# An attention layer's output projection as three half-precision products of split operands, in an audio tower kernel

## Chip, cores and metric

The kernel runs on one core of a Trainium2 chip. The metric is the device time of one execution in microseconds (us), lower is better. Before the change the median of 3 runs is 470.28 us (469.56 to 471.12).

## What is computed

One layer of an audio tower on 16 clips, each of which becomes 128 tokens of 256 features:

```python
h = tok(x)                                # conv + projection: (16, 128, 256)
h = h + attn(layernorm(h))                # latent attention, 16 heads of 16
h = h + ffn(layernorm(h))                 # 8 experts, each takes its 512 best tokens

# the end of attn:
att = softmax(scores)                     # causal
y = einsum('bhqk,bhkd->bhqd', att, v)
y = y.transpose(0, 2, 1, 3).reshape(b, t, c)
return y @ Wc                             # Wc: (256, 256), the output projection
```

All inputs and outputs are float32. The experts choose tokens by their router scores, so the features that reach the router have to be nearly exact.

## The kernel before

The five engines each run a program of their own, written out in order by hand; semaphores tie them together. An engine takes its instructions in the order of its program, so a wait holds back all that stands behind it. Engine names in the profile: PE is TensorE (PEld its weight loads), DVE VectorE, ACT ScalarE, POOL GpSimd, SP the queue that issues DMAs. The stages are a prologue (convolution, effective weights), 16 attention steps, a drain with the router, a search for the 512 best tokens of each expert, and 8 experts with an indirect gather and scatter.

Nearly all large products are **split**: an operand in float32 is held as two float16 halves, `high = f16(s*x)` and `low = f16(s*x - high)`, and the product is high x high + high x low + low x high. `split_terms` (L474) lists these three products for each of the two blocks of 128 contraction rows, six matmuls in all. `project` (L476) uses it for the q, k and v projections with the weights `wqkv`, and takes them against `xT`, whose high part ACT writes (`high_xT`, L1194) and whose low part DVE writes (`low_xT`, L760). The output projection is the exception: `out_proj` (L561) multiplies float32 `ynT` with float32 `wc`, one `matmul` call for each of the two blocks.

A **step** b of the attention stage works on three clips at once: the scores of clip b, the front (normalised input, q, k, v) of clip n = b + 1, and the tail (values, division, output projection) of clip o = b - 1. Clip o's path in it is:

- PE `values(o)` (L542) in two halves, into the PSUM bank `tail`.
- DVE `divide(o)` (L832) writes `yn`.
- PE `yn_t(o)` (L554) transposes it back into columns 0 to 255 of `tail`.
- ACT `save_ynT(o)` (L1242) copies this to `ynT` in SBUF.
- PE `out_proj(o)` writes columns 256 to 511 of `tail`.
- DVE `add_attention(o)` (L841) adds it to the residual `resid`; it signals `h2_ready`, which the DMA of the result and the next `values` wait for.

The order around it, per engine, in a step with front and tail:

- PE: `scores_for_max(b, 0)` (L514), `xhat_t(n)` (L467), `scores_for_max(b, 1)`, `values(o, 0)`, `qk(n)`, `v(n)`, `max_t(b)` (L525), `values(o, 1)`, `scores_t(b)` for both halves (L529), `yn_t(o)`, `qk_t(n)` (L493), `out_proj(o)`; then the next step's `scores_for_max`.
- DVE: `high_p(o)` (L807), `low_xT(n)`, `row_max(b)` for both halves (L813), `split_max(b)`, `rope(n)`, `divide(o)`, `split_qk(n)`, `low_v(n)`, `norm1`, `stats`, `save_qkT(n)` (L799), `add_attention(o)`; then the next step's `high_p`.
- ACT: `high_xT(n)`, `save_qk(n)`, `save_mT(b)`, `high_v(n)`, `high_q(n)`, `exp_high(b)` (L1230), `exp(b, 0)`, `save_ynT(o)`, `save_kT(n)`, `exp(b, 1)` (L1236).
- POOL: `low_p(b, 0)` and `low_p(b, 1)` (L367; the instruction is at L372).

Step 0 has no tail. Step 14 is followed by step 15, which has no front: there DVE runs `early_roots()` (L845, some 20 small operations) ahead of `add_attention(14)`. After step 15 stands the drain: on PE `values(15)`, `yn_t(15)`, `x2_t(0, 0)` (L567), `out_proj(15)`, `x2_t(1, 1)` and the router; on DVE `high_p(15)`, `low_p(15, 1)`, `divide(15)`, `norm2(0, 0)`, `norm2(1, 1)` (L765 is the line of the instruction), `add_attention(15)`.

The weights `wc` arrive with the load `later`. The router's weights come with the same load and are split once, between step 0 and step 1: ACT at L1328 writes the high part, DVE at L970 the low part. Between these steps PE only waits for the load (`ld_later`).

Of the kernel before, what the change touches and what calls it, by code (L numbers as in the profile page):

```python
# [22 lines left out]
F16 = mybir.dt.float16  # L23
# [3 lines left out]
ALU = mybir.AluOpType  # L27
ACT = mybir.ActivationFunctionType
AX = mybir.AxisListType

P = 128
NB, T, C = 16, 128, 256
# [12 lines left out]
FT, CT, ST = FF // P, C // P, CAP // P  # L45
# [16 lines left out]
WSCALE = 64.0  # L62
# [12 lines left out]
def at(base, n):  # L75

    return max(base + n, 0) if isinstance(base, int) else base + n if n else base


def build(nc, a, out, table):  # L80
    with ExitStack() as ctx:  # L81
        def sb(name, shape, dt=F32):
            return ctx.enter_context(nc.sbuf_tensor(name, shape, dt))

        def sem(name):
            return ctx.enter_context(nc.semaphore(name))
# [6 lines left out]
        tail = ctx.enter_context(nc.psum_tensor("tail", [P, 512], F32))  # L93
# [18 lines left out]
        wc = later[:, 0:CT * C].rearrange("p (k c) -> p k c", k=CT)  # L112
# [40 lines left out]
        lift = sb("lift", [P, 1])  # L153
        rden = sb("rden", [P, H])
        yn = sb("yn", [P, H, DH])
        ynT = sb("ynT", [P, CT, P])
        x2 = [sb(f"x2_{i}", [P, 2, C]) for i in range(2)]
        x2T = [sb(f"x2T{i}", [P, 2, 2, CT, P], F16) for i in range(2)]
        wr_parts = sb("wr_parts", [P, 2, CT, E], F16)
# [66 lines left out]
        ld_later = sem("ld_later")  # L226
# [52 lines left out]
        yn_ready = sem("yn_ready")  # L279
        ynT_ready = sem("ynT_ready")  # L280
        ynT_saved = sem("ynT_saved")
        attn_ready = sem("attn_ready")
        h2_ready = sem("h2_ready")
        x2_ready = sem("x2_ready")
# [91 lines left out]
        def flat(t):  # L376
            return t.rearrange("p a b -> p (a b)")
# [45 lines left out]
        def _(pe):  # L423
            mm, tr = pe.matmul, pe.transpose
# [49 lines left out]
            split_terms = [(i, j, k) for i, j in ((0, 0), (0, 1), (1, 0)) for k in range(CT)]  # L474
# [84 lines left out]
                x.then_inc(ynT_ready, 1)  # L559

            def out_proj(b):  # L561
                pe.wait_ge(ynT_saved, at(b, 1))
                for k in range(CT):
                    x = mm(tail[:, C:2 * C], ynT[:, k, :], wc[:, k, :], start=k == 0, stop=k == CT - 1)  # L564
                x.then_inc(attn_ready, 1)

            def x2_t(g, p):  # L567
# [16 lines left out]
            def step(b, p, has_front=True, has_tail=True, has_conv=False):  # L584
                n, o = at(b, 1), at(b, -1)
                scores_for_max(b, p, 0)
                if has_front:
                    xhat_t(n)
                scores_for_max(b, p, 1)
                if has_tail:  # L590
                    values(o, 1 - p, 0)
                if has_front:
                    qk(n)
                if has_front:
                    v(n)
                if has_conv:
                    conv(PAIRS - 1)
                max_t(b)
                if has_tail:
                    values(o, 1 - p, 1)  # L600
                scores_t(b, p, 0)
                scores_t(b, p, 1)
                if has_tail:
                    yn_t(o)
                if has_front:
                    qk_t(n)
                if has_tail:
                    out_proj(o)
# [11 lines left out]
            pe.wait_ge(h_saved, PAIRS - 1)  # L620
            pe.wait_ge(pick_ready, 1)
            step(0, 0, has_tail=False, has_conv=True)
            pe.wait_ge(ld_later, 16)
            step(1, 1)
            with pe.Fori(2, NB - 3, 2) as b:
                step(b, 0)
# [21 lines left out]
            for i in range(ROUNDS):  # L648
                for b in range(NB):
                    if b in (0, FIRST):  # L650
                        pe.wait_ge(s_cmp, 2 * i + (1 if b == 0 else 2))
                    x = mm(front[:, 0:CANDS * E], ones_bf[:, :], flat(reach[:, b, :, :]), start=b == 0, stop=b == NB - 1)  # L652
# [79 lines left out]
        def _(ve):  # L732
            tt, ts, cp = ve.tensor_tensor, ve.tensor_scalar, ve.tensor_copy
# [3 lines left out]
            def feat(b):  # L737
                return resid[:, bass.ds(b, 1), :].rearrange("p a c -> p (a c)")
# [21 lines left out]
            def low_xT(b):  # L760
                ve.wait_ge(xT_hi, at(b, 1))
                tt(flat(xT[:, 1, :, :]), front[:, 0:C], flat(xT[:, 0, :, :]), ALU.subtract).then_inc(xT_lo, 1)
# [5 lines left out]
            def norm1(b):  # L768
                ve.wait_ge(xhatT_ready, b)
                normalise(b, xhat[:, :]).then_inc(xhat_ready, 1)  # L770
# [23 lines left out]
            def low_v(b, p):  # L794
                ve.wait_ge(v_hi, at(b, 1))
                tt(vv[p][:, 1, :, 0:DH], v_ps[:, 0:C].rearrange("p (h d) -> p h d", d=DH), vv[p][:, 0, :, 0:DH],
                   ALU.subtract).then_inc(v_lo, 1)
# [9 lines left out]
            def high_p(b):  # L807

                ve.wait_ge(exp_done[1], at(b, 1))
                ve.wait_ge(pv_done[1], b)  # L810
                cp(ph[:, 0, H // 2:, :], pT[:, H // 2:, :]).then_inc(p_hi[1], 1)

            def row_max(b, half):  # L813
                ve.wait_ge(S_ready[half], at(b, 1))
                if not half:
                    ve.wait_ge(mst_ready, b)
                    ve.wait_ge(qT_saved, at(2 * b, 2))
                ve.tensor_reduce(negmax[:, 8 * half:8 * half + 8],  # L818
                                 ring[half][:, :].rearrange("q (h k) -> q h k", h=8), AX.X, ALU.max,
                                 negate=True).then_inc(row_maxed[half], 1)  # L820

            def split_max(b):
                ve.wait_ge(row_maxed[0], at(b, 1))
                ve.wait_ge(row_maxed[1], at(b, 1))
                ve.wait_ge(mT_ready, b)
                both = negmax.unsqueeze(1).to_broadcast([P, 2, H])
                cp(mst[:, :].rearrange("q (s c) -> q s c", s=2)[:, :, 0:H], both).then_inc(s_mhi, 1)
                ve.wait_ge(s_mhi, at(b, 1))
                tt(mst[:, :].rearrange("q (s c) -> q s c", s=2)[:, :, H:2 * H], both,
                   mst[:, :].rearrange("q (s c) -> q s c", s=2)[:, :, 0:H], ALU.subtract).then_inc(mst_ready, 1)  # L830

            def divide(b):  # L832
# [5 lines left out]
                tt(yn[:, :, :], y[:, :, 0:DH], rden[:, :].unsqueeze(2).to_broadcast([P, H, DH]),  # L838
                   ALU.mult).then_inc(yn_ready, 1)

            def add_attention(b):  # L841
                ve.wait_ge(attn_ready, at(b, 1))
                tt(feat(b), tail[:, C:2 * C], feat(b), ALU.add).then_inc(h2_ready, 1)  # L843

            def early_roots():  # L845

# [4 lines left out]
            def step(b, p, has_front=True, has_tail=True, has_next=True, has_stats=True, has_conv=False,  # L851
                     has_root=False):
                n, o = at(b, 1), at(b, -1)
                if has_tail:
                    high_p(o)
                if has_front:
                    low_xT(n)
                row_max(b, 0)
                row_max(b, 1)
                split_max(b)  # L860
                if has_front:
                    rope(n)
                if has_tail:
                    divide(o)
                if has_front:
                    split_qk(n)
                    low_v(n, 1 - p)
                if has_root:
                    ve.wait_ge(first_root, ROOT_OPS)
                if has_next:  # L870
                    norm1(at(b, 2))
                if has_conv:
                    conv_stats(5)
                    conv_stats(6)
                    conv_stats(7)
                    ve.wait_ge(s_stats, NB)
                    aggregate(range(EARLY, NB), first_stats, 2)
                if has_stats:
                    stats(at(b, -2), s_stats2)
                if not has_front:  # L880
                    early_roots()
                if has_front:
                    save_qkT(n, 1 - p)
                if has_tail:
                    add_attention(o)

            def expert_bias(e, p):
# [78 lines left out]
            conv_stats(3)  # L966
            conv_stats(4)
            step(0, 0, has_tail=False, has_stats=False, has_conv=True)
            ve.wait_ge(wr_hi, 1)
            ve.scalar_tensor_tensor(wr_parts[:, 1, :, :], wr[:, :, :], WSCALE, wr_parts[:, 0, :, :],  # L970
                                    ALU.mult, ALU.subtract).then_inc(wr_lo, 1)
# [8 lines left out]
            def norm2(g, p):  # L980
                ve.wait_ge(x2T_ready, at(g, -1))
                normalise(2 * g, x2[p][:, 0, :])
                normalise(at(2 * g, 1), x2[p][:, 1, :]).then_inc(x2_ready, 1)
# [9 lines left out]
            divide(NB - 1)  # L993
            norm2(0, 0)
            norm2(1, 1)
            add_attention(NB - 1)
            stats(NB - 1, s_stats2)

# [191 lines left out]
        def _(sc):  # L1190
            def copy(dst, src):
                return sc.activation(dst, src, ACT.Copy)  # L1192
# [49 lines left out]
            def save_ynT(b):  # L1242
                sc.wait_ge(ynT_ready, at(b, 1))
                sc.wait_ge(attn_ready, b)
                copy(flat(ynT[:, :, :]), tail[:, 0:C]).then_inc(ynT_saved, 1)

            def high_x2T(g, p):
                sc.wait_ge(x2T_ready, at(g, 1))
# [76 lines left out]
            high_v(0, 0)  # L1325
            step(0, 0, has_tail=False, has_conv=True)
            sc.wait_ge(ld_later, 16)
            sc.activation(wr_parts[:, 0, :, :], wr[:, :, :], ACT.Copy, scale=WSCALE).then_inc(wr_hi, 1)  # L1328
            step(1, 1)
            with sc.Fori(2, NB - 3, 2) as b:  # L1330
# [206 lines left out]
```

## Time and profile before

| what | value |
|---|---|
| median of 3 runs | 470.28 us |
| the profiled execution's own time | 471.62 us |
| its span, first to last instruction | 469.8 us |
| busy: PE, DVE, ACT, POOL | 386.1, 347.8, 238.0, 209.0 us |
| mean granted TensorE clock | 0.892 |
| attention steps 1 to 14 | about 44 to 189 us of the span |
| step 15, drain and router | about 189 to 224 us |

The profile comes from one execution. In the page's table of 40 slices PE is busy 9 tenths or more in most slices of the attention stage, and DVE 8; the granted clock is full there and about half in the search for the tokens. A line such as L564 is a line of the kernel; copies by ACT and the subtraction of `low_p` go through helpers, so they carry the helper's line (L1192, L372) and are told apart by the names of what they write. A matmul's duration includes its way through the array, so matmuls in a row overlap: the distance of their starts, not the duration, is what each occupies. In a row of the timeline that merges several instructions (x4, x6) the second number runs from the first start to the last end.

### The profile page before, as it was taken

How to read it: one execution, taken by the hardware profiler on the slowest of the kernel's cores; microseconds unless marked ns; L12 is line 12 of the kernel's file. 1: busy time of each engine (PE TensorE's matmuls, PEld its weight loads, DVE VectorE, ACT ScalarE, POOL GpSimd, SP SyncE). 2: the span in 40 equal slices, each digit the busy share in tenths (PEclk: the TensorE clock that was granted, in tenths of full speed). 3: DMA queues.
4: the chain of work that ended last, by engine and by line, in shares of the span. 5: the costliest groups of instructions: out<-in, count | busy, mean ns of one | idle time of the engine just before them, and what ended most of it. 6: DMA issues, size and time to landing. Idle time of an engine off the chain costs nothing. (4 is left out here: it accounts for less than half of the span.)

```text
span 469.8 us, 11188 instructions
## 1 busy us (share of the span) xinstructions
PE 386.1 (82%) x4188; PEld 255.6 (54%) x4188; DVE 347.8 (74%) x788; ACT 238.0 (51%) x381; POOL 209.0 (44%) x159
## 2 busy tenths in 40 slices
PE   5986998999999999757223139999999999999993
PEld 3443665666665666436222024858585857676662
DVE  1888788888888888767899644868686868666641
ACT  2735555666655566413300017574849394939440
POOL 2203543334444334409910051658484838480613
PEclk9988899999999999855555558999999999999998
DMA  8950000000000000000050520272736364554413
GB/s 261 335 182 1 15 13 13 11 11 11 11 22 11 11 11 13 13 22 2 0 186 0 179 70 24 53 217 59 213 66 206 85 194 120 155 144 113 45 12 34
DMA packets 22318, 36.95 MB, mean 79 GB/s; under 512 B 1841, under 2 KB 18226, under 8 KB 21682
## 3 DMA queue, kind: packets, MB, share of 16 engines
q1 hardware_dynamic: 16146, 28.05, 17.8%
q0 software_dynamic: 6144, 8.52, 10.1%
q8 instruction: 18, 0.29, 0.2%
q14 instruction: 10, 0.08, 0.1%
HBM read 28.11 MB, written 8.45 MB: 78 GB/s over the span
## 5 line engine op out<-in xcount | busy, mean ns | idle before, releaser
L372 POOL TENSOR_TENSOR ph<-pT,ph 128x1024 f16<-128x1024 f32 x31 | 66.0, 2130 | 109.3 <-ACT pT L1239 96.8
L688 PE MATMUL ring<-kT,wh 128*128 128x512 f16 x384 | 87.9, 388 | 1.4 <-DVE kT L1146 1.4
L1392 POOL DMA_INDIRECT out<-parts,token_of x32 | 69.1, 2159 | 34.4 <-DVE parts L1162 29.9
L1385 POOL DMA_INDIRECT got<-token_rows,token_of x32 | 39.6, 1237 | 84.2 <-issue 39.4
L1350 ACT ACTIVATE xwin<-ring,b1e 128x512 f16<-128x512 f32 x64 | 44.0, 687 | 58.1 <-PE ring L688 56.8
L1151 DVE TENSOR_TENSOR xwin<-pT,xwin 128x512 f16<-128x512 f32 x64 | 44.1, 691 | 39.4 <-ACT pT L1355 39.3
L688 PEld LDWEIGHTS ring<-kT,wh 128*128 128x128 f16 x384 | 37.6, 99 | 46.1 <-issue 3.6
L1355 ACT ACTIVATE pT<-ring,b1e 128x512 f32<-128x512 f32 x64 | 43.5, 679 | 0.0
L707 PE MATMUL ring<-wh,xwin 128*128 128x256 f16 x384 | 43.2, 273 | 0.0
L707 PEld LDWEIGHTS ring<-wh,xwin 128*128 128x128 f16 x384 | 37.5, 98 | 4.4
L818 DVE TENSOR_REDUCE front<-ring 128x8 f32<-128x1024 f32 x32 | 37.7, 1225 | 0.2 <-issue 0.2
L1239 ACT ACTIVATE pT<-ring,lift 128x1024 f32<-128x1024 f32 x32 | 36.0, 1126 | 0.0
L895 DVE SCALAR_TENSOR_TENSOR wh<-stage,wh 128x1024 f16<-128x1024 f32 x28 | 34.0, 1215 | 0.0
L1259 ACT ACTIVATE wh<-stage 128x1024 f16<-128x1024 f32 x32 | 31.2, 1068 | 0.0
L1192 ACT ACTIVATE kT<-v_ps 128x512 f16<-128x512 f32 x8 | 4.8, 597 | 49.6 <-PE v_ps L676 49.6
L652 PE MATMUL front<-reach,ones_bf 128*128 128x56 bf16 x160 | 10.9, 229 | 22.9 <-DVE reach L1056 22.9
L481 PE MATMUL qk_ps<-wqkv,xT 128*128 128x512 f16 x96 | 25.8, 410 | 0.6 <-DVE wqkv L757 0.6
L549 PE MATMUL tail<-vv,ph 128*128 128x17 f16 x256 | 22.7, 173 | 4.0 <-DVE resid L843 2.5
L1203 ACT ACTIVATE qk<-qk_ps 128x256 f32<-128x256 f32 x16 | 6.1, 383 | 38.9 <-PE qk_ps L481 38.9
L549 PEld LDWEIGHTS tail<-vv,ph 128*128 128x128 f16 x256 | 20.1, 96 | 8.1 <-issue 6.5
L707 PE MATMUL front<-wh,xwin 128*128 128x256 f16 x192 | 22.6, 273 | 1.7 <-issue 0.7
L564 PE MATMUL tail<-later,ynT 128*128 128x256 f32 x64 | 18.9, 420 | 4.5 <-ACT ynT L1192 4.5
(216 smaller groups left out, 843.7 us busy)
## 6 DMA issues: line engine op xcount, KB each, us to landing
stage<-in_w SPq DMA_DIRECT2D x16, 1024.0 KB, 6.2
stage<-in_wd SPq DMA_DIRECT2D x3, 1024.0 KB, 11.3
token_rows<-rows SPq DMA_DIRECT2D x1, 2112.0 KB, 8.2
out<-resid SPq DMA_DIRECT2D x16, 128.0 KB, 1.7
b<-in_b SPq DMA_DIRECT2D x1, 1024.0 KB, 18.8
later<-in_later SPq DMA_DIRECT2D x1, 777.0 KB, 15.8
xwin<-in_xwin SPq DMA_DIRECT2D x2, 384.0 KB, 8.9
early<-in_early SPq DMA_DIRECT2D x1, 644.0 KB, 13.2
```

Source lines behind the costliest of these rows:

```text
L372: e.tensor_tensor(ph[:, 1, h, :], pT[:, h, :], ph[:, 0, h, :], ALU.subtract).then_inc(p_lo[half], 1)
L549: mm(o, ph[:, 0, n, :], vv[p][:, 0, h, :], start=True, stop=False)
L688: x = mm(o, W1[p][i][:, k, f * P:(f + 1) * P], gT[j][:, k, :], start=n == 0, stop=n == len(split_terms) - 1)
L707: x = mm(o, hid[i][:, f, t * P:(t + 1) * P], W2[p][j][:, f, :], start=n == 0, stop=n == len(terms) - 1)
L818: ve.tensor_reduce(negmax[:, 8 * half:8 * half + 8], ring[half][:, :].rearrange("q (h k) -> q h k", h=8), AX.X, ALU.max, negate=True).then ...
L895: x = ve.scalar_tensor_tensor(lo, src, WSCALE, hi, ALU.mult, ALU.subtract)
L1151: tt(hid[1][:, f, :], relu[:, f % 4, :], hid[0][:, f, :], ALU.subtract).then_inc(hid_lo, 1)
L1239: sc.activation(flat(pT[:, 8 * half:8 * half + 8, :]), ring[half][:, :], ACT.Exp, bias=lift[:, :]).then_inc(exp_done[half], 1)
L1350: sc.activation(hid[0][:, f, :], h1, ACT.Relu, bias=bias, scale=1.0 / WSCALE).then_inc(hid_hi, 1)
L1355: sc.activation(relu[:, f % 4, :], h1, ACT.Relu, bias=bias, scale=1.0 / WSCALE).then_inc(relu_done, 1)
L1385: gp.indirect_dma_start(got[p][:, t, :], None, table, bass.IndirectOffsetOnAxis(ap=token_of[:, e, t:t + 1], axis=0)).then_inc(got_in, 16)
L1392: gp.indirect_dma_start(out_rows, bass.IndirectOffsetOnAxis(ap=token_of[:, e, t:t + 1], axis=0), contrib[:, t, :], None, compute_op=ALU.ad ...
```

## The change

`ynT` becomes two float16 parts. ACT's copy now rounds to the high part; a new DVE operation `low_ynT` writes the low part, and PE waits for this one instead. `wc` is split once into `wc_parts`, scaled by `WSCALE` = 64, between step 0 and step 1, by one operation on ACT and one on DVE, each ahead of the split of the router's weights; PE waits there for `wc_lo` instead of the load. `out_proj` issues the six matmuls of `split_terms`. `add_attention` multiplies by 1/64 as it adds.

```diff
-        ynT = sb("ynT", [P, CT, P])
+        ynT = sb("ynT", [P, 2, CT, P], F16)
+        wc_parts = sb("wc_parts", [P, 2, CT, C], F16)
...
             def out_proj(b):
-                pe.wait_ge(ynT_saved, at(b, 1))
-                for k in range(CT):
-                    x = mm(tail[:, C:2 * C], ynT[:, k, :], wc[:, k, :], start=k == 0, stop=k == CT - 1)
+                pe.wait_ge(ynT_lo, at(b, 1))
+                for n, (i, j, k) in enumerate(split_terms):
+                    x = mm(tail[:, C:2 * C], ynT[:, i, k, :], wc_parts[:, j, k, :], start=n == 0,
+                           stop=n == len(split_terms) - 1)
                 x.then_inc(attn_ready, 1)
...
             step(0, 0, has_tail=False, has_conv=True)
-            pe.wait_ge(ld_later, 16)
+            pe.wait_ge(wc_lo, 1)
             step(1, 1)
...
+            def low_ynT(b):
+                ve.wait_ge(ynT_saved, at(b, 1))
+                tt(flat(ynT[:, 1, :, :]), tail[:, 0:C], flat(ynT[:, 0, :, :]), ALU.subtract).then_inc(ynT_lo, 1)
+
             def add_attention(b):
                 ve.wait_ge(attn_ready, at(b, 1))
-                tt(feat(b), tail[:, C:2 * C], feat(b), ALU.add).then_inc(h2_ready, 1)
+                ve.scalar_tensor_tensor(feat(b), tail[:, C:2 * C], 1.0 / WSCALE, feat(b), ALU.mult,
+                                        ALU.add).then_inc(h2_ready, 1)
...
                 if has_front:
                     save_qkT(n, 1 - p)
                 if has_tail:
+                    low_ynT(o)
                     add_attention(o)
...
             step(0, 0, has_tail=False, has_stats=False, has_conv=True)
+            ve.wait_ge(wc_hi, 1)
+            ve.scalar_tensor_tensor(wc_parts[:, 1, :, :], wc[:, :, :], WSCALE, wc_parts[:, 0, :, :],
+                                    ALU.mult, ALU.subtract).then_inc(wc_lo, 1)
             ve.wait_ge(wr_hi, 1)
...
             norm2(1, 1)
+            low_ynT(NB - 1)
             add_attention(NB - 1)
...
-                copy(flat(ynT[:, :, :]), tail[:, 0:C]).then_inc(ynT_saved, 1)
+                copy(flat(ynT[:, 0, :, :]), tail[:, 0:C]).then_inc(ynT_saved, 1)
...
             step(0, 0, has_tail=False, has_conv=True)
             sc.wait_ge(ld_later, 16)
+            sc.activation(wc_parts[:, 0, :, :], wc[:, :, :], ACT.Copy, scale=WSCALE).then_inc(wc_hi, 1)
             sc.activation(wr_parts[:, 0, :, :], wr[:, :, :], ACT.Copy, scale=WSCALE).then_inc(wr_hi, 1)
```

## Rows read from the trace of the kernel before

**Rows 1.** Windows: us, busy (instructions) by engine, granted clock, DMA share, GB/s.
```profile
125.00:135.00 10.00, 9.41 (x153) 6.25 (x149) 8.60 (x23) 6.15 (x12) 4.26 (x2) 1.00 0.04 13
...
201.00:202.00 1.00, 0.37 (x14) 0.40 (x15) 0.93 (x5) 0.00 (x0) 0.00 (x0) 0.50 0.00 0
```

**Rows 2.** Waits from 60 to 200 us: engine's line, releaser, total, times, longest.
```profile
DVE resid L843 <- PE tail L564: 9.7, 13, 0.8
DVE ph L811 <- ACT pT L1239: 4.1, 13, 0.5
```

**Rows 3.** Timeline, turn of one step: start, us, engine, line, out<-in, count [idle before].
```profile
126.24 0.38 ACT L1192 ACTIVATE ynT<-tail 128x256 f32<-128x256 f32 x1
126.43 0.76 DVE L805 COPY qT<-front 128x512 f16<-128x512 f16 x2
126.49 2.13 POOL L372 TENSOR_TENSOR ph<-pT,ph 128x1024 f16<-128x1024 f32 x1 [5.13 <-ACT pT L1239]
...
126.68 1.13 PE L564 MATMUL tail<-later,ynT 128*128 128x256 f32 x4 [0.28 <-ACT ynT L1192]
127.46 1.15 ACT L1239 ACTIVATE pT<-ring,lift 128x1024 f32<-128x1024 f32 x1
...
127.74 0.40 PE L521 MATMUL ring<-kT,qT 64*128 64x128 f16 x8
127.96 0.42 DVE L843 TENSOR_TENSOR resid<-tail,resid 128x256 f32 x1 [0.78 <-PE tail L564]
...
128.64 0.69 DVE L811 CAST ph<-pT 128x1024 f16<-128x1024 f32 x1 [0.25 <-ACT pT L1239]
...
128.88 0.38 ACT L1192 ACTIVATE xT<-front 128x256 f16<-128x256 f32 x1 [0.28 <-PE front L471]
...
129.30 0.42 DVE L762 TENSOR_TENSOR xT<-front,xT 128x256 f16<-128x256 f32 x1
```

**Rows 4.** Timeline: the next step's v projection, and `add_attention` five steps later.
```profile
131.43 0.82 PE L481 MATMUL v_ps<-wqkv,xT 128*128 128x256 f16 x6
...
178.81 0.42 DVE L843 TENSOR_TENSOR resid<-tail,resid 128x256 f32 x1 [0.77 <-PE tail L564]
```

**Rows 5.** Timeline, step 15, which has no front.
```profile
193.13 0.23 PE L527 MATMUL front<-ident_bf,mst 128*128 128x128 bf16 x1 [2.08 <-DVE mst L829]
...
197.83 2.12 POOL L372 TENSOR_TENSOR ph<-pT,ph 128x1024 f16<-128x1024 f32 x1 [5.34 <-ACT pT L1239]
...
197.90 2.09 DVE L362 TENSOR_SCALAR newton<-newton 128x14 f32<-128x14 f32 x1
...
198.02 1.13 PE L564 MATMUL tail<-later,ynT 128*128 128x256 f32 x4 [0.48 <-ACT ynT L1192]
...
201.06 0.42 DVE L843 TENSOR_TENSOR resid<-tail,resid 128x256 f32<-128x256 f32 x1
```

**Rows 6.** Timeline, between step 0 and step 1.
```profile
43.36 0.25 ACT L1328 ACTIVATE wr_parts<-later 128x16 f16<-128x16 f32 x1
43.43 0.76 DVE L805 COPY qT<-front 128x512 f16<-128x512 f16 x2
...
44.00 0.61 PE L521 MATMUL ring<-kT,qT 64*128 64x128 f16 x8 [3.04 <-DVE qT L805]
```

**Rows 7.** Groups by line and form: busy us, mean ns of one, idle before.
```profile
L1192 ACT ACTIVATE parts<-qk 128x512 f16<-128x512 f32 x16 | 10.1, 629 | 0.6 <-DVE qk L781 0.5
...
L1157 DVE SCALAR_TENSOR_TENSOR qT<-ring,b 128x256 f32<-128x256 f32 x16 | 6.8, 425 | 11.1 <-PE ring L707 11.1
...
L1046 DVE SCALAR_TENSOR_TENSOR wh<-stage,wh 128x512 f16<-128x512 f32 x8 | 5.7, 710 | 0.0
```

**Rows 8.** Timeline, the drain.
```profile
205.40 1.38 DVE L765 TENSOR_SCALAR x<-resid,mv,rstd 128x256 f32<-128x256 f32 x4
...
206.27 0.38 ACT L1192 ACTIVATE ynT<-tail 128x256 f32<-128x256 f32 x1 [7.30 <-PE tail L558]
...
207.10 1.91 PE L564 MATMUL tail<-later,ynT 128*128 128x256 f32 x4
```

More of the change, by code:

```diff
@@ L281, in build @@
         ynT_saved = sem("ynT_saved")
+        ynT_lo = sem("ynT_lo")
+        wc_hi = sem("wc_hi")
+        wc_lo = sem("wc_lo")
         attn_ready = sem("attn_ready")
```

## Prediction

> **What bounds the kernel now.** The change lies in the attention stage, so I read the windows of that stage first. In a stretch of 10 us PE is busy for 9.41 us and DVE for 8.60, at a granted clock of 1.00 [rows 1]; ACT and POOL have room. Neither PE nor DVE is full, so shares don't settle it. The waits come next: in the whole stage DVE waits in two places only, 13 times each. It waits for the output projection in `add_attention` (9.7 us in all, 0.75 a step), and right behind that for ACT's last exponential in `high_p` (4.1 us, 0.3 a step) [rows 2]. So both waits of the engine with the long queue lie at the turn of a step, where the change is made.
>
> Then the timeline of that turn [rows 3]. Two chains meet in it:
>
> - ACT's: `ynT` copied until 126.62, two copies of `kT`, the exponential from 127.46 to 128.61, then DVE's `high_p` from 128.64 to 129.33.
> - PE's: `ynT` ready at 126.62, `out_proj` from 126.68, the scores of the next step from 127.74, `xhat_t` behind them, ACT's copy of `xT` from 128.88 to 129.26, then DVE's `low_xT` at 129.30.
>
> DVE reaches `low_xT` at the end of `high_p`, 129.33 less the small overlap of two instructions in a row, and `xT` was there at 129.26. The two chains arrive within 0.1 us of each other. Behind `low_xT` DVE has no wait worth naming until the next turn, and the rest of the step (maxima, rope, division, splits) hangs on it, on PE too, which waits for the maxima. So a delay of PE's chain at the turn lengthens the step almost one for one, while a gain of it is worth nothing, as ACT's chain stays. From 127.96 to 178.81 `add_attention` comes five times more: a step takes 10.17 us [rows 3, 4].
>
> **The change part by part.**
>
> *The wait in a full step.* PE no longer waits for ACT's copy but for `low_ynT`, and that stands in DVE's program behind `save_qkT`. This ends at 126.43 + 0.76 = 127.19, that is 0.57 after `ynT` is there [rows 3]. `low_ynT` reads 128x256 from PSUM and subtracts, as `low_xT` does in 0.42 [rows 3]. With the usual overlap of some 0.07 it runs from 127.12 to 127.54, and PE starts 0.06 later, the distance from 126.62 to 126.68: at 127.59 in place of 126.68, **0.91 later**. Queued behind this wait on PE are `scores_for_max(b, 0)`, `xhat_t` and the rest of the next step.
>
> *The matmuls.* The four float32 matmul records take 1.13 from first start to last end, and the next work starts after 1.06 [rows 3]. Six float16 matmuls of the same 256 columns are in the trace: `v` takes 0.82 [rows 4]. **0.31 shorter.** Between nothing saved and all but 0.6 us of the 1.06 saved I take the 0.31, since that row has the same shape and count.
>
> *Together* PE's chain ends 0.91 - 0.31 = **0.60 later** per step. `add_attention` moves by as much, from 127.96 to 128.56, and ends at 128.98; it costs the same as before, as the same kind of three-operand instruction takes 0.425 from PSUM [rows 7]. `high_p` then starts at about 128.95 in place of 128.64 (the exponential ended at 128.61, so its wait is gone) and ends at 129.64. `xT` is ready at 129.86. So `low_xT` starts at 129.90, again 0.60 later, set by `xT`. The DMA of the result and the next `values` wait for `add_attention`, and have time. POOL's `low_p` of the second half follows `high_p` and moves 0.3, and is needed three microseconds later.
>
> This holds for the 13 projections of steps 1 to 13, each followed by a step with a front: 13 x 0.60 = **7.8 us**. The ends: 0.45 a step if the matmuls hide more, 0.91 if they save nothing.
>
> *Step 14.* Step 15 has no `low_xT`; only `high_p` moves, since `add_attention` is 0.6 later and 0.3 of that was wait: **0.2 to 0.3**, and I take 0.2.
>
> *Step 15.* Here `low_ynT(14)` stands behind `early_roots`, which ends at about 201.0, while PE did this projection at 198.02, out of the way [rows 5]. Now it comes after the roots: `low_ynT` from 201.06 to 201.48, `out_proj` from 201.54, and `add_attention` behind it. The granted clock is 0.50 there, the lower level of 1.2 GHz [rows 1]; at it four float32 matmuls take 1.91 in place of 1.13 [rows 5, 8], 1.7 times as long, so I put six float16 ones at 0.82 x 1.7 = 1.4. That ends at 202.94, and with the 0.15 from PE's last end (127.81) to DVE's start (127.96) [rows 3] `add_attention` starts at 203.1 in place of 201.06: **2.0 us**. At full clock it would be 1.45. Everything after it on DVE, to the last division, follows.
>
> *Between step 0 and 1.* ACT's split of `wc` is a copy of 128x512 to float16, 0.63 [rows 7], and can begin where the router's split began, 43.36 [rows 6]: it ends at 43.99, covered by `save_qkT`, which ends at 44.19. DVE's part, 0.71 [rows 7], has no cover: it ends at 44.9, and PE, which started step 1 at 44.00 [rows 6], waits for it. **0.9 us**, between 0.6 and 1.6: PE has stood for 3.04 there, and how soon its clock comes back can move by a little. No DMA is added or moved.
>
> *The drain.* `norm2` ends at 206.78, `ynT` is there at 206.65, so `low_ynT` ends at 207.2 and PE starts 0.15 later than 207.10; six matmuls take 1.4 in place of 1.91 [rows 8]. **-0.3 us.**
>
> Sum: 7.8 + 0.2 + 2.0 + 0.9 - 0.3 = **10.6 us**. The profiled execution took 471.6, 1.3 above the median of the runs shown; on it the changed kernel would take 482.2, and as a median 470.3 + 10.6 = **480.9 us**. Router, token search and experts get the same work at the same distance.
>
> **A rule against the change.** The added DVE work falls into POOL's `low_p`, 126.49 to 128.62 [rows 3], and there is one place where such an overlap is dear: the root operation L362 took 2.09, ending as POOL's 197.83 to 199.95 did [rows 5]. But `add_attention`, which like `low_ynT` has one operand in PSUM and one in SBUF, ran inside POOL's operation in 0.42 [rows 3], so I add nothing. The Trainium skill says in "SBUF — State Buffer", section "Who interferes with whom", that VectorE and GpSimd share a pair of ports under an exclusive lock, which a VectorE instruction with two SBUF inputs contends for when GpSimd reads SBUF. The low part of `wc` is such an instruction; by that rule it would cost up to 2 us more, once, if it met POOL, whose next operation however waits for a DVE instruction that comes after it.
>
> **The rivals.**
>
> 1. *Slack takes the delay, only the one-offs stay* (5%): 2.0 + 0.9 - 0.3 gives 472.9. For it: the two waits of DVE are 1.05 a step together. Against it: `xT` was ready only 0.07 ahead of its use.
> 2. *The shorter matmuls win* (2%): with the wait unharmful each of 15 projections gives 0.31, 4.7 us, less 0.6 for weights and drain: 466.2, faster. It decides if `low_ynT` is done by 126.93, 0.31 after `ynT`; but `save_qkT` alone ends at 127.19, and ACT's chain would have to be slack besides. Something in between with no change gets 3%.
> 3. *The clock falls in the steps* (6%). PE now stands for 0.28 ahead of `out_proj`, and will for 1.2. After a wait of 2.08 the clock did fall [rows 1, 5]. If the projection, scores and `xhat_t` behind it (some 1.7 us) then run 1.7 times as long, that is 1.2 more a step, 15.6 in all: 496.5.
> 4. *DVE's new operation is held by POOL* (2%): `low_ynT` would start at 128.62, 1.5 later: 13 x 1.5 = 19.5, 500.4.
>
> That the float16 matmuls save nothing (2 in 100) is the upper bound of the sum: 484.9.
>
> **The numbers.** The likeliest case, 82%, gives 480.9. Its bounds are 13 x 0.45 + 0 + 1.45 + 0.6 - 0.4 = 7.5 and 13 x 0.91 + 0.3 + 2.0 + 1.6 - 0.2 = 15.5, so 477.8 to 485.8. The range is 477.0 to 486.5; the clock's case and the hidden delay stay outside. A measurement of this kernel can tell some 0.3%, 1.4 us, from no change. Faster has 2%, same 3%, slower 95%.
>
> **What would show it.** In the changed profile a step takes about 10.8 in place of 10.17; `out_proj` starts 0.06 after `low_ynT` and 0.9 to 1.0 after ACT's `ynT`; its six records take 0.8; the wait of `high_p` for the exponential is gone, and `low_xT` waits a little for `xT`; the granted clock stays 1.00. Wrong would be: a step still near 10.2, matmul rows of more than 1 us, a clock below 1.00 between 60 and 190 us, or `low_ynT` of more than 0.5.

## Result and profile after

The changed kernel takes 480.3 us (median of 4 runs, 479.38 to 480.95) against 469.92 before (4 runs): ratio 1.021, 95% interval 1.019 to 1.023. It is 10.4 us slower; forecast were 480.9 us and +10.6, in a range of 477.0 to 486.5.

The profiled execution took 479.38 us, the fastest of the four, and its span is 477.6. The one before was the slowest of its four, so the two spans differ by 7.8 only. Against the 10.4 of the medians, 0.6 of what is missing lies ahead of the first exponential of step 0 and 1.2 in the experts, neither of which the change touches; so the stage is compared by its own marks.

The page's first line and the window of the same stretch as in [rows 1], then the waits from 60 to 208 us (engine's line, releaser, total, times, longest):

```profile
PE 379.5 (79%) x4220; PEld 251.5 (53%) x4220; DVE 353.9 (74%) x805; ACT 238.7 (50%) x382; POOL 208.7 (44%) x159
```
```profile
125.00:135.00 10.00, 8.37 (x149) 5.73 (x148) 8.27 (x23) 6.26 (x11) 3.84 (x3) 1.00 0.04 13
```
```profile
PE tail L568 <- DVE ynT L848: 15.4, 13, 1.2
...
DVE resid L852 <- PE tail L568: 13.2, 13, 1.0
DVE xT L767 <- ACT xT L1207: 2.5, 8, 0.4
```

PE has less to do and stands more: 8.37 us busy in ten where it had 9.41. It now waits 1.2 us a step for `low_ynT`. On DVE the wait for the projection has grown from 0.75 to 1.0 a step, the wait of `high_p` for the exponential [rows 2] is gone, and `low_xT` waits for `xT` in 8 of 13 steps. The clock stays at 1.00.

The turn of a step in the timeline (start, us, engine, line, names):

```profile
130.30 0.38 ACT L1207 ACTIVATE ynT<-tail 128x256 f16<-128x256 f32 x1
130.48 0.75 DVE L810 COPY qT<-front 128x512 f16<-128x512 f16 x2
130.55 2.13 POOL L376 TENSOR_TENSOR ph<-pT,ph 128x1024 f16<-128x1024 f32 x1 [5.13 <-ACT pT L1254]
...
131.16 0.41 DVE L848 TENSOR_TENSOR ynT<-tail,ynT 128x256 f16<-128x256 f32 x1
131.51 1.15 ACT L1254 ACTIVATE pT<-ring,lift 128x1024 f32<-128x1024 f32 x1
...
131.62 0.83 PE L568 MATMUL tail<-wc_parts,ynT 128*128 128x256 f16 x6 [1.18 <-DVE ynT L848]
...
132.39 0.40 PE L525 MATMUL ring<-kT,qT 64*128 64x128 f16 x8
132.61 0.42 DVE L852 SCALAR_TENSOR_TENSOR resid<-tail,resid 128x256 f32 x1 [1.04 <-PE tail L568]
...
132.95 0.68 DVE L816 CAST ph<-pT 128x1024 f16<-128x1024 f32 x1
...
133.94 0.42 DVE L767 TENSOR_TENSOR xT<-front,xT 128x256 f16<-128x256 f32 x1 [0.32 <-ACT xT L1207]
```

Against [rows 3]: `ynT` is there at 130.68. Before, PE began 0.06 later; now 0.94 later, 0.05 behind the end of `low_ynT` at 131.57. The next scores start 0.77 after the projection in place of 1.06. So the scores come 1.71 after `ynT` in place of 1.12, and `low_xT` 3.26 after it in place of 2.68. From the first `add_attention` to the 14th (57.23 to 196.88, before 56.28 to 188.81) a step takes 10.74 us in place of 10.19. `low_ynT` took 0.41 although POOL's operation ran all the time around it.

Step 15 and the drain:

```profile
208.68 0.42 DVE L848 TENSOR_TENSOR ynT<-tail,ynT 128x256 f16<-128x256 f32 x1
209.16 1.46 PE L568 MATMUL tail<-wc_parts,ynT 128*128 128x256 f16 x6 [4.04 <-DVE ynT L848]
210.66 0.42 DVE L852 SCALAR_TENSOR_TENSOR resid<-tail,resid 128x256 f32<-128x256 f32 x1 [1.56 <-PE tail L568]
...
216.76 1.46 PE L568 MATMUL tail<-wc_parts,ynT 128*128 128x256 f16 x6
```

The projection of step 15 now stands behind the roots, at the half clock, 1.46 us long, and `add_attention` 1.98 behind the roots' end.

All of it in one table, by marks on DVE in the two profiles:

| stretch | before | after | difference | forecast |
|---|---|---|---|---|
| first exponential of step 0 to first `add_attention` | 15.86 | 17.43 | +1.57 | +1.5 (0.9 + one turn) |
| to the 14th, 13 steps | 132.53 | 139.65 | +7.12 | +7.8 |
| to the 15th (step 15) | 12.25 | 13.78 | +1.53 | +1.6 (0.2 + 2.0 - 0.6) |
| to the 16th (drain) | 7.99 | 7.60 | -0.39 | -0.3 |

The differences add up to 9.8, the forecasts to 10.6. Each column comes from one execution, and the first stretch depends on how long its clock stayed at the lower level, as a run below shows.

### The profile page after: what moved, and what is told of

Same layout as the page of the kernel before. It is cut to its first block and busy times, and to the rows that moved or that the text cites. A ratio compares the mean times of both kernels' runs of the same rounds, so it can differ in the third digit from the quotient of the medians.

```text
span 477.6 us, 11270 instructions
## 1 busy us (share of the span) xinstructions
PE 379.5 (79%) x4220; PEld 251.5 (53%) x4220; DVE 353.9 (74%) x805; ACT 238.7 (50%) x382; POOL 208.7 (44%) x159
## 5 line engine op out<-in xcount | busy, mean ns | idle before, releaser
L568 PE MATMUL tail<-wc_parts,ynT 128*128 128x256 f16 x96 | 14.5, 292 | 20.6 <-DVE ynT L848 20.6
```

## Experiments

The runs were made on several chips, each with runs of the kernel before beside them, so ratios are the safer numbers. "Step" is the distance of the first and the 14th `add_attention` over 13.

### What the wait and the matmuls are worth alone

**No low part of y.** The third product repeats high x high, so the projection is not the reference's.

```diff
-                pe.wait_ge(ynT_lo, at(b, 1))
+                pe.wait_ge(ynT_saved, at(b, 1))
...
-                    x = mm(tail[:, C:2 * C], ynT[:, i, k, :], wc_parts[:, j, k, :], start=n == 0,
+                    x = mm(tail[:, C:2 * C], ynT[:, 0, k, :], wc_parts[:, j, k, :], start=n == 0,
...
-                    low_ynT(o)
                     add_attention(o)
```

> Leaves out the low part of y: low_ynT is gone, PE waits for ACT's copy as before the change, and the third product takes the high part again, so there are still six half-precision matmuls. The split of wc and the scaled addition stay. My theory (the wait for low_ynT is the whole cost per step, and PE's shorter matmuls are worth nothing because ACT's exponential and high_p set the turn): a step takes 10.19 us again, as before the change, high_p waits 0.3 us or more for the exponential, and the time is 470.3 us, 0 to 1 above the kernel before. Rival 1 (the shorter matmuls win once nothing holds them): a step of 9.9 us, 466 us. Rival 2 (the cost comes from something else of the change, such as the six matmuls, the scaled addition or the half-precision copy): a step stays near 10.74 us, about 480.

Measured: 469.52 us, ratio 0.997 (0.995 to 0.999), step 10.09. Its turn, and DVE's waits:

```profile
127.04 0.38 ACT L1205 ACTIVATE ynT<-tail 128x256 f16<-128x256 f32 x1
...
127.47 0.83 PE L568 MATMUL tail<-wc_parts,ynT 128*128 128x256 f16 x6 [0.29 <-ACT ynT L1205]
...
128.24 0.40 PE L525 MATMUL ring<-kT,qT 64*128 64x128 f16 x8
```
```profile
DVE ph L816 <- ACT pT L1252: 7.9, 13, 0.8
DVE resid L852 <- PE tail L568: 5.8, 13, 0.5
```

The cost is gone, so it is not the six matmuls, the scaled addition or the half-precision copy. And the 0.29 us that the matmuls save a step are worth 0.10 a step: then `high_p` stands for the exponential, 0.6 a step in place of 0.3 [rows 2], and ACT's chain is the floor. I had said they were worth nothing; that was off by 0.1, and the time came out 0.8 below the one I gave. The rival's 9.9 and 466 did not come.

**The wait alone, with the old projection.**

```diff
-                pe.wait_ge(ynT_saved, at(b, 1))
+                pe.wait_ge(ynT_lo, at(b, 1))
...
+            def low_ynT(b):
+                ve.wait_ge(ynT_saved, at(b, 1))
+                tt(flat(ynT_low[:, :, :]), tail[:, 0:C], flat(ynT[:, :, :]), ALU.subtract).then_inc(ynT_lo, 1)
...
+                    low_ynT(o)
                     add_attention(o)
```

> The kernel before, with its projection in whole precision, plus one thing: a DVE subtraction of the same shape at low_ynT's places, into a spare tile, and PE waits for it ahead of the projection. My theory: PE starts 0.88 us later and nothing is saved on the matmuls, so a step takes 10.19 + 0.85 = 11.05 us; with 2.5 us in step 15 the time is 484 us. Rival 1 (slack in the turn takes part of a delay): the step takes less than 10.7. Rival 2 (the half-precision matmuls are the cost, not the wait): a step near 10.2, and about 470.

Measured: 484.14 us, ratio 1.028 (1.025 to 1.031), step 11.05.

```profile
131.72 0.38 ACT L1200 ACTIVATE ynT<-tail 128x256 f32<-128x256 f32 x1
131.92 0.76 DVE L807 COPY qT<-front 128x512 f16<-128x512 f16 x2
132.59 0.41 DVE L845 TENSOR_TENSOR ynT_low<-tail,ynT 128x256 f16<-128x256 f32 x1
...
133.06 1.13 PE L566 MATMUL tail<-later,ynT 128*128 128x256 f32 x4 [1.18 <-DVE ynT_low L845]
...
134.12 0.40 PE L523 MATMUL ring<-kT,qT 64*128 64x128 f16 x8
```

This is the delay without the saving, and nearly all of it came: PE starts the scores 2.02 behind `ynT` in place of 1.12, 0.90 later, and the step is 0.86 longer.

**The subtraction twice.**

```diff
+                tt(flat(ynT_spare[:, :, :]), tail[:, 0:C], flat(ynT[:, 0, :, :]), ALU.subtract)
                 tt(flat(ynT[:, 1, :, :]), tail[:, 0:C], flat(ynT[:, 0, :, :]), ALU.subtract).then_inc(ynT_lo, 1)
```

> The changed kernel with the subtraction of low_ynT done twice, the first time into a spare tile. My theory: all time of DVE between save_qkT and the projection is on the path, so a step grows by the distance of two such operations, 0.35 us, to 11.09 us, and the time by 15 x 0.35 = 5.3 us to 485.6. Rival (low_ynT is hidden and only its semaphore or its place counts): step 10.74, time 480.3.

Measured: 486.06 us, ratio 1.033 (1.030 to 1.037), step 11.08: 0.34 more, the whole distance of two such operations. The path has no slack for DVE's work there.

### Where the delay sits in the queue

**`low_ynT` ahead of `save_qkT`.**

```diff
+                if has_tail:
+                    low_ynT(o)
                 if has_front:
                     save_qkT(n, 1 - p)
                 if has_tail:
-                    low_ynT(o)
                     add_attention(o)
```

> The changed kernel with low_ynT ahead of save_qkT in DVE's program in all steps with a front, nothing else. My theory (the cost is low_ynT's place in DVE's queue): PE starts the projection 0.5 us after ACT's copy of ynT in place of 0.94, a step takes 10.35 us, and the time falls by 13 x 0.4 = 5 us to 475. Rival (the pushed back save_qkT takes its place, since the next scores need qT): PE's scores start no earlier than now, a step of 10.7 us, and about 480.

Measured: 475.4 us, ratio 1.011 (1.008 to 1.015), step 10.33.

```profile
127.85 0.38 ACT L1208 ACTIVATE ynT<-tail 128x256 f16<-128x256 f32 x1
128.27 0.42 DVE L848 TENSOR_TENSOR ynT<-tail,ynT 128x256 f16<-128x256 f32 x1 [0.34 <-ACT ynT L1208]
128.61 0.74 DVE L810 COPY qT<-front 128x512 f16<-128x512 f16 x2
128.75 0.83 PE L568 MATMUL tail<-wc_parts,ynT 128*128 128x256 f16 x6 [0.75 <-DVE ynT L848]
...
129.51 0.40 PE L525 MATMUL ring<-kT,qT 64*128 64x128 f16 x8
```

The same work in another order gives back 0.41 of the 0.55 us a step. PE starts 0.52 behind `ynT` (128.23), and the later `qT` costs nothing, since the projection covers it.

**Only the last two matmuls wait.** DVE is not to read the bank `tail` while PE writes to it, so the projection moves to the free half of v's bank, `v_ps`; it therefore also waits for DVE's `low_v`.

```diff
-                pe.wait_ge(ynT_lo, at(b, 1))
+                pe.wait_ge(ynT_saved, at(b, 1))
+                pe.wait_ge(v_lo, at(b, ahead))
                 for n, (i, j, k) in enumerate(split_terms):
-                    x = mm(tail[:, C:2 * C], ynT[:, i, k, :], wc_parts[:, j, k, :], start=n == 0,
+                    if n == 2 * CT:
+                        pe.wait_ge(ynT_lo, at(b, 1))
+                    x = mm(v_ps[:, C:2 * C], ynT[:, i, k, :], wc_parts[:, j, k, :], start=n == 0,
...
```

> The changed kernel, but out_proj starts at ACT's copy of ynT and waits for low_ynT only ahead of its last two matmuls, the ones that read the low part. So that DVE may read PSUM while PE writes, the projection goes to the free half of v's bank. My theory (only matmuls that need the low part are held): the last of them ends 1.16 us after ynT in place of 1.7, a step takes 10.25 us, step 15 loses 0.8 less, and the time is 473.0. Rival (any wait for DVE in the projection costs the whole delay, or the bank costs something): a step above 10.5, over 477.

Measured: 475.12 us, ratio 1.011 (1.006 to 1.015), step 10.45. The direction is right, the size is 2 us short. The steps are not alike: they take 10.27 and 10.69 in turn. Two turns, a long one at 118.98 and a short one at 129.66:

```profile
118.98 0.39 PE L571 MATMUL v_ps<-wc_parts,ynT 128*128 128x256 f16 x2 [0.27 <-DVE ynT L851]
...
119.64 0.40 PE L525 MATMUL ring<-kT,qT 64*128 64x128 f16 x8 [0.27 <-issue]
...
129.66 0.39 PE L571 MATMUL v_ps<-wc_parts,ynT 128*128 128x256 f16 x2 [0.27 <-DVE ynT L851]
...
129.98 0.40 PE L525 MATMUL ring<-kT,qT 64*128 64x128 f16 x8
```

From the last two matmuls to the scores it is 0.66 in one and 0.32 in the other, and the profile names nothing that held the scores. PE's program is a loop that takes two steps a turn.

**The same with PE's loop written out.**

```diff
-            with pe.Fori(2, NB - 3, 2) as b:
+            for b in range(2, NB - 2, 2):
                 step(b, 0)
                 step(b + 1, 1)
```

> The kernel of e3_late_wait with PE's loop over the steps 2 to 13 written out, the other engines' loops as they are. In e3 the steps alternate between 10.27 and 10.69 us, and in the long ones PE stands 0.3 us ahead of the scores without a releaser. My theory (that is the jump back of PE's loop, two steps a turn, which the wait ahead of the last two matmuls has left bare): all steps take 10.27 us, and the time falls by 5 or 6 x 0.42 to 472.9. Rival (the alternation comes from another engine's loop or from an order of events that repeats every second step): the steps alternate as before and the time stays at 475.1.

Measured: steps of 10.28 and 10.36, 10.32 in the mean; 474.81 us, ratio 1.011 (1.008 to 1.014). The long steps are gone:

```profile
117.27 0.38 ACT L1210 ACTIVATE ynT<-tail 128x256 f16<-128x256 f32 x1
...
118.60 0.39 PE L571 MATMUL v_ps<-wc_parts,ynT 128*128 128x256 f16 x2 [0.28 <-DVE ynT L851]
...
118.93 0.40 PE L525 MATMUL ring<-kT,qT 64*128 64x128 f16 x8
```

In the step that was long before, the scores now follow the last two matmuls after 0.33. So the gap was the loop's jump. An alternation of 0.08 is left; the kernel before has one of 0.14 (10.12 and 10.26), and the changed one 0.08. In the profile the router's end comes 1.3 us sooner, counted from the first exponential. The median shows only 0.3 of it, and the ratio nothing: the steps came close to the forecast (10.32 in the mean against 10.27), the time stayed 1.9 above the one I gave.

**The loop of the kernel before written out**, the same edit alone:

> The kernel before with nothing but PE's loop over the steps written out, to see how much of a gain is the loop's alone. My theory: the four long float32 matmuls cover the jump, so it gives nothing, 0 to 0.4 us. Rival (the jump costs in every kernel): up to 2 us less.

Measured: 470.97 us, ratio 1.002 (1.000 to 1.004), step 10.20, as before. The jump is hidden there. The forecast gain did not come; the median is 0.2% above the kernel before, with an interval that all but touches 1.000, and the two profiles don't show a loss (the spans are 469.3 and 469.8). Whether the longer program costs anything outside the steps is not shown.

### The one-off terms

**`low_ynT` of step 15 inside the roots**, ahead of the second round's `tensor_scalar`:

```diff
+                if n == 1 and between:
+                    between()
                 e.tensor_scalar(t, t, -0.5, 1.5, ALU.mult, ALU.add).then_inc(done, 1)
...
-                inverse_roots(ve, s_root, 1, slice(0, NB - LATE))
+                inverse_roots(ve, s_root, 1, slice(0, NB - LATE), between=lambda: low_ynT(NB - 2))
```

> The changed kernel with low_ynT of step 15 placed inside the 20 root operations, at the time when ynT is ready, in place of behind them; the steps with a front are as changed (10.74 us). My theory (step 15's term of 2.0 us is the projection behind the roots): add_attention follows the roots at once, the time falls by 1.9 to 2.0 us, to 478.3. Rival (DVE's wait inside the roots or POOL's hold on an operation moves the roots by as much): no gain, 480.3.

Measured: 478.52 us, ratio 1.017 (1.013 to 1.021); from the 14th to the 15th `add_attention` 11.78 in place of 13.78.

```profile
206.05 2.12 POOL L378 TENSOR_TENSOR ph<-pT,ph 128x1024 f16<-128x1024 f32 x1 [5.33 <-ACT pT L1257]
206.31 0.42 DVE L850 TENSOR_TENSOR ynT<-tail,ynT 128x256 f16<-128x256 f32 x1 [0.23 <-ACT ynT L1210]
206.65 1.55 DVE L368 TENSOR_SCALAR newton<-newton 128x14 f32<-128x14 f32 x1
```

The 2.0 us come back in the profile, 1.8 in the median. The subtraction seems to have been free even on DVE, as the root operation behind it ends with POOL's in either case. It took 2.09 before [rows 5] and takes 1.55 here, and ends at 208.20 where POOL ends at 208.17.

**No wait for `wc_lo` at step 1.**

```diff
-            pe.wait_ge(wc_lo, 1)
+            pe.wait_ge(ld_later, 16)
             step(1, 1)
```

> The changed kernel without PE's wait for wc_lo at the start of step 1; the order is kept since low_ynT(0), which PE waits for ahead of the first projection, comes after the split of wc on DVE. My theory (PE's first scores and xhat_t wait for the split for 0.8 us): the time falls by 0.6 to 0.8 us to 479.6. Rival (DVE's own two operations, which stay ahead of high_p and low_xT, hold step 1 anyway): 480.3.

Measured: 478.55 us, ratio 1.015 (1.011 to 1.019): 1.75 us less, more than the wait is long. From step 0's first exponential to the first `add_attention` it takes 15.20 in place of 17.43, less than even before the change (15.86). Windows of the changed kernel and of this one (whose whole run lies 1.0 us later on its axis), with the granted clock behind the engines:

```profile
48.00:50.00 2.00, 2.00 (x6) 0.75 (x5) 1.44 (x3) 0.00 (x0) 1.44 (x7) 0.50 0.00 0
50.00:52.00 2.00, 2.00 (x32) 1.54 (x30) 1.10 (x4) 0.66 (x2) 0.83 (x4) 0.70 0.00 0
```
```profile
48.00:50.00 2.00, 2.00 (x15) 1.13 (x13) 1.43 (x4) 0.38 (x1) 1.42 (x8) 0.88 0.00 0
50.00:52.00 2.00, 2.00 (x62) 1.62 (x59) 1.86 (x7) 1.42 (x4) 1.51 (x7) 1.00 0.02 4
```

The clock came back from 1.2 to 2.4 GHz sooner, and PE was busy all of that time. The wait explains 0.84: PE's first scores of step 1 start 4.42 behind that exponential with it and 3.58 without it, and 3.58 before the change.

The rest is the clock, and it comes without this edit too. The kernel before with PE's loop written out has the same program as the kernel before up to step 2, and yet takes 14.63 over this stretch in place of 15.86. The same two windows, first of the kernel before, then of that run:

```profile
48.00:50.00 2.00, 2.00 (x6) 0.64 (x5) 1.33 (x3) 0.00 (x0) 1.43 (x7) 0.50 0.00 0
50.00:52.00 2.00, 2.00 (x46) 1.78 (x45) 1.21 (x5) 0.84 (x3) 0.83 (x5) 0.88 0.00 0
```
```profile
48.00:50.00 2.00, 2.00 (x19) 0.92 (x16) 1.88 (x4) 0.00 (x0) 1.50 (x7) 0.61 0.04 8
50.00:52.00 2.00, 2.00 (x49) 1.76 (x47) 1.28 (x5) 0.97 (x3) 1.43 (x8) 1.00 0.00 0
```

In the kernel before and the changed one the clock stays at the lower level for some 7 us here, in these other two profiles for some 3.5. Like compared with like, 15.20 is 0.57 more than 14.63, the delay of one turn; 17.43 is 1.57 more than 15.86, that turn and the wait. The 1.23 us between 14.63 and 15.86 came with one and the same program. Taken off the 2.23 that this run gains on the changed one, they leave 1.0 for the wait, near its 0.84. The 1.75 of the medians is more, but four runs each on different chips don't tell it from that: the intervals of the two ratios, 1.019 to 1.023 and 1.011 to 1.019, touch.

### Versions without the cost

**All four edits** (the last two matmuls wait, `low_ynT` first, inside the roots, no wait for `wc_lo`):

> The edits of e3, e5, e6 and e7 together. My theory: with low_ynT first in the queue the four matmuls that need no low part cover it whole, so the projection ends 0.8 us after ynT and save_qkT is 0.4 later but before that; the step falls to the floor that ACT's chain sets, 10.09 to 10.15 us as in the run that left out the low part, and the time to 480.3 - 13 x 0.62 - 2.0 - 0.8 = 469.4, within 0.5 percent of the kernel before, with half precision and nothing left out. Rival (the terms overlap): a step of 10.25 or more, 472 or more.

Measured: 469.9 us, ratio 0.999 (0.996 to 1.001), step 10.16, of 10.05 and 10.27 in turn. The whole loss is given back with half precision and nothing left out; and nothing is gained.

**The same with PE's loop written out:**

> The kernel of e8_combined with PE's loop over the steps written out. My theory: its long steps of 10.27 us fall to the 10.05 of the others, 1.2 us in all, to 468.7, that is 0.2 to 0.4 percent under the kernel before. Rival: no change, 469.9.

Measured: 470.62 us, ratio 1.001 (1.000 to 1.003), step 10.16, of 10.05 and 10.27 as before. A miss: here the alternation is not PE's loop. The trace says where it is. ACT's last exponential and DVE's `high_p` behind it, in a long step and in the next, short one:

```profile
95.14 1.15 ACT L1260 ACTIVATE pT<-ring,lift 128x1024 f32<-128x1024 f32 x1
...
96.53 0.69 DVE L821 CAST ph<-pT 128x1024 f16<-128x1024 f32 x1 [0.74 <-ACT pT L1260]
...
105.41 1.15 ACT L1260 ACTIVATE pT<-ring,lift 128x1024 f32<-128x1024 f32 x1
...
106.59 0.69 DVE L821 CAST ph<-pT 128x1024 f16<-128x1024 f32 x1 [0.53 <-ACT pT L1260]
```

`high_p` starts about 0.24 behind the exponential's end at the start of steps 6, 8, 10 and 12, 0.49 at that of step 4, and 0.03 at all others from 2 to 14. Those five are the steps that open a turn of DVE's loop, which runs over steps 4 to 13; steps 2 and 14, outside of it, show none. (ACT's loop starts at step 2.) So the delay goes with DVE's loop; no run wrote that loop out to prove it. In the kernel before it is there too, with 0.12 in place of 0.24 and 0.14 in place of 0.49.

**The copy of the high part on DVE too**, on top of that:

```diff
             def low_ynT(b):
-                ve.wait_ge(ynT_saved, at(b, 1))
+                ve.wait_ge(ynT_ready, at(b, 1))
+                cp(flat(ynT[:, 0, :, :]), tail[:, 0:C]).then_inc(ynT_saved, 1)
+                ve.wait_ge(ynT_saved, at(b, 1))
...
-                if has_tail:
-                    save_ynT(o)
```

> The kernel of e10_combined_unrolled with the copy of the high part of ynT moved from ACT to DVE, right ahead of low_ynT. My theory (ACT's chain from the first exponential to the last sets the step once the projection does not): ACT's second half starts its exponential 0.26 us sooner, DVE fills a wait it has anyway, and a step falls by 0.12 to 0.25 us, the time by 1.5 to 3 us to 466.5. Rival (the step is then set by DVE, which gets 0.34 us more work): steps of 10.05 or more, 468.7 or more.

Measured: 467.47 us, ratio 0.994 (0.992 to 0.996), step 10.01.

```profile
125.34 0.40 DVE L853 CAST ynT<-tail 128x256 f16<-128x256 f32 x1
...
125.77 0.42 DVE L855 TENSOR_TENSOR ynT<-tail,ynT 128x256 f16<-128x256 f32 x1
125.79 0.85 PE L573 MATMUL v_ps<-wc_parts,ynT 128*128 128x256 f16 x6 [0.31 <-DVE ynT L853]
...
127.64 0.69 DVE L821 CAST ph<-pT 128x1024 f16<-128x1024 f32 x1 [0.42 <-ACT pT L1262]
```

It is faster than both kernels, by 0.6% against the one before, and the step is 0.15 shorter than without the edit. But the mechanism is only in part the one I gave. The second exponential starts 2.15 behind the first in place of 2.21, so 0.06 sooner and not 0.26: the copies of `kT` now start 0.04 behind the end of PE's transposes `qk_t`, which they read, so PE holds ACT there. It ends 0.09 sooner. The rest of the gain is that `high_p` lags 0.12 in place of 0.24 at the turns of DVE's loop; the reason for that is open. `high_p` still waits 0.5 a step for ACT.

## Why the prediction was right

One number orders all runs but the last of this table: how long after `ynT` is in SBUF PE starts the next scores.

| kernel | scores after `ynT`, us | step, us |
|---|---|---|
| no low part of y | 0.82 | 10.09 |
| all four edits, loop written out | 0.94 | 10.16 |
| before | 1.12 | 10.19 |
| low part first in the queue | 1.28 | 10.33 |
| last two matmuls wait, loop written out | 1.28 | 10.32 |
| changed | 1.71 | 10.74 |
| old projection with the wait | 2.02 | 11.05 |
| subtraction twice | 2.05 | 11.08 |
| all four edits, high part on DVE | 0.94 | 10.01 |

Above 1.12 the step follows almost one for one, at 0.8 to 1; below it flattens, as ACT's chain takes over; the last row, where ACT has one copy less, lies below the others. The kernel before sits at the knee.

- *What bounds it*: right. A delay of PE's chain was paid nearly in full, and what is left without it is ACT's chain. That a gain of PE's chain is worth nothing was a little wrong: 0.10 of 0.30 a step is to be had.
- *The wait in a full step*: 0.91 later forecast, 0.88 measured. *The matmuls*: 0.31 shorter forecast, 0.29 measured. *Together* 0.60 forecast and 0.59 measured for the scores, but the step grew by 0.55, as at the knee the first part of a delay is not paid in full. This is the term that was over-sized: 7.1 in place of 7.8.
- *Step 14 and 15*: 1.53 against 1.6; shown by the run that moves `low_ynT` into the roots.
- *Between step 0 and 1*: 0.9 forecast; the first scores came 0.84 later, and the stretch 1.57 longer with a turn in it. The split of `wc` took 0.66 on ACT and 0.68 on DVE. That 1.57 came out so close to 1.5 needed both profiles to have the same 7 us at the lower clock; one of each kind would have been 1.2 off.
- *The drain*: -0.39 against -0.3. From there to the router's logits the profile of the changed kernel takes 0.47 less, with the clock at 1.00 from about 218.5 to 222 where it was 0.50 before. The kernel before with its loop written out has such a stretch as well, and takes 0.53 less; changed kernels without one take 0.2 less. So half of it or more belongs to the execution and not to the change.
- *A rule against the change*: POOL did not hold `low_ynT` (0.41 inside 130.55 to 132.68), which the trace of before had said by `add_attention`. By what the Trainium skill's "SBUF — State Buffer" says in "Who interferes with whom", a VectorE instruction with at most one SBUF input outside the two-port modes does not contend; the trace agrees. The low part of `wc`, to which the prediction applied the rule for two SBUF inputs, took its 0.68 while POOL stood idle (43.48 to 44.16, between POOL's operations at 41.07 and 44.93), so it put that rule to no test.
- *Rivals*: slack did not take the delay (the old projection with the wait lost 0.86 a step), the shorter matmuls did not win (0.10 a step), and the clock did not fall in the steps though PE stood for 1.2 us in each. The fall that the prediction sets behind the wait of 2.08 is not in the row it names, at 201, but in the windows from 194 to 197, which show 0.50.
- *The total*: 10.4 against 10.6 is closer than the parts earn. By the marks of the stage the difference is 9.8, 0.7 of the missing 0.8 is the over-sized step, and the interval of the ratio, 1.019 to 1.023, spans 8.9 to 10.8 us. That the medians came within 0.2 us of the forecast is in part luck.

## What to carry to other kernels

Before making a product cheaper, look at what its new operands need and where that stands in a queue. Here 0.3 us less on PE cost 0.9 us of waiting, of which 0.47 was the new operation with its signal and 0.42 its place behind two copies. Where two chains meet within 0.1 us, look at both: a delay of PE's was paid at 0.8 to 1, a gain on it alone at a third, and with nothing left out the kernel got faster than before only when ACT was relieved as well. A delay of ACT's chain was not tried. And let only those matmuls wait that read the late operand, if the bank allows it. Before a gain at the start of the stage is put down to an edit, compare the granted clock of the two profiles: with one and the same program, 3.5 us more at the lower clock went with 1.2 us in this stretch.

## What was not expected of the hardware

- Forecast from rows, and borne out: two float32 products of 128x256 are four matmul records that occupy PE for 1.06 us at the full clock, and the six half-precision ones occupy it for 0.77: the split is cheaper even with three products in place of one.
- The jump back of PE's loop shows as 0.34 us (0.66 against 0.32) where the last matmuls ahead of it were waiting for another engine, and costs 0.33 in that step (10.69 against 10.36 with the loop written out); with four long matmuls ahead of it nothing is seen of it (10.20 us a step with and without the loop before the change). With all four edits the scores come 0.24 later in every second step, the profile then names DVE's `qT` as what they wait for, and writing the loop out removes it (1.17 and 0.93 behind `ynT`, then 0.93 in all), without any gain for the step. The Trainium skill, "Advanced Engine Details and Errata", section "Control Flow Timing", gives some 51 ns for a plain branch and 108 ns for a compare-and-branch; these runs show the gap as a whole and not its parts.
- DVE's first instruction in a turn of its own loop, `high_p`, starts 0.12 to 0.27 us behind the end of the exponential that it waits for, where it takes 0.03 in the steps between (up to 0.49 on entry to the loop). With all four edits that is 0.2 us every second step, and the profile puts it down to ACT.
